# A capped expert layer: outputs added into three totals, the shared expert placed earlier, the choice made in halves

### What does this kernel compute?

```python
# layer 0: E = 64 experts, K = 6 a token, at most CAP = 128 tokens an expert
scores = softmax(xf @ gate_w.T)
_, idx = top_k(scores + gate_b, K)
weights = take_along_axis(scores, idx)
xb = zeros((E, CAP, D)).at[se, pos].set(xf[tok], mode='drop')     # pos: rank of the token in its expert
h = silu(einsum('ecd,eid->eci', xb, w1)) * einsum('ecd,eid->eci', xb, w3)   # I = 176
yb = einsum('eci,edi->ecd', h, w2)
y = zeros_like(xf).at[tok].add(yb[se, pos] * weights * (pos < CAP))
z = silu(xf @ ws1.T) * (xf @ ws3.T) @ ws2.T                        # shared expert, 352 wide
x = x + y + z
# layer 1: K = 8 out of 4 of 8 groups, no cap, weights normed to 2.5; shared expert 128 wide
```

### Which lines change?

In the capped layer:

- The table of tokens is kept by token alone (64 columns instead of 128). The scores are written to HBM behind each token's normed row, and a gather brings 320 numbers a row instead of 256; the block's output is multiplied by its own expert's score as it leaves PSUM.
- The scatter writes no row of its own for each choice: it adds into row `tok` of one of three totals (`y00`, `y01`, `y02`, block number modulo 3). An adding scatter waits for the one before it on the same total. Empty slots add into rows of their own behind the totals.
- The combination adds three totals, four tiles at a time.
- Of the shared expert's 12 units (first products, gate) 7 are in the routing, 3 ahead of the expert blocks, 2 behind them.
- 16 buffers of expert weights, filled during the routing, in place of 8.

In both layers the routing's loops are unrolled, one turned copy is read by everything, the choice is made for tiles 0 to 7 and then 8 to 15, and expert stage and combination are one program. In the uncapped layer all 4 shared units are in the routing.

```diff
-           "y0": ([T * K0, D], F32)
+           **{f"y0{n}": ([T + P, D], F32) for n in range(NSUM)}          # NSUM = 3
-    R = 8
+    R, XR = 16 if capped else 8, 4
+    UNITS = NSB * NG
+    FIRST, SECOND = (2, 7) if capped else (2, 4)
...
 # routing, TensorE
+                    for m in range(FIRST):
+                        units(m)
+                    pe.wait_ge(rs("hs"), FIRST)
+                    for n in range(2):
+                        for k in range(K):
+                            pe.wait_ge(rs("oh"), K * n + k + 1)
+                            for ranks, w in ((psl, ltrib), (pst, onesb)):
+                                mm = pe.matmul(ranks[:, HN * n:HN * n + HN, :], w[:, :], oh[:, HN * n:HN * n + HN, k, :], start=(k == 0), stop=(k == K - 1))
                     mm.then_inc(rs("ranks"), 1)
+                    for m in range(FIRST, SECOND):
+                        units(m)
...
 # experts, GpSimd
                     def rows(b):
                         j, n = b % R, b // R
                         if n:
-                            g.wait_ge(xs("xb", j), 16 * n)
-                            g.wait_ge(xs("xb_used", j), n)
+                            g.wait_ge(xs("yb", b % 2), (b - R) // 2 + 1)
+                            if capped:
+                                g.wait_ge(xs("y_added", (b - R) % NSUM), 16 * ((b - R) // NSUM + 1))
...
                     def outputs(b):
-                        j, n = b % R, b // R
+                        s, n = b % NSUM, b // NSUM
                         g.wait_ge(xs("yb", b % 2), b // 2 + 1)
-                        g.indirect_dma_start(out=y, out_offset=bass.IndirectOffsetOnAxis(ap=dest[:, b:b + 1], axis=0), in_=yb[:, j, :],
-                                             in_offset=None, bounds_check=T * K - 1, oob_is_err=False).then_inc(xs("y_stored", j), 16)
+                        if n:
+                            g.wait_ge(xs("y_added", s), 16 * n)
+                        g.indirect_dma_start(out=totals[s], out_offset=bass.IndirectOffsetOnAxis(ap=dest[:, b:b + 1], axis=0), in_=yb[:, b % R, :],
+                                             in_offset=None, compute_op=ALU.add).then_inc(xs("y_added", s), 16)
...
 # experts, VectorE
-                        v.tensor_copy(yb[:, j, :], psyy[u][:, 0:D]).then_inc(xs("yb", u), 1)
+                        if capped:
+                            v.tensor_scalar(yb[:, j, :], psyy[u][:, 0:D], xb[:, j, bass.ds(R * p + j + D, 1)], None, ALU.mult).then_inc(xs("yb", u), 1)
...
 # behind the blocks, VectorE
+                    for t in range(NT):
+                        if t % 2 == 0 and t // 2 < len(LATE):
+                            shared_gated(v, LATE[t // 2], pgu[1])
+                        v.wait_ge(xs("out"), t + 1)
+                        v.tensor_tensor(X[:, t, :], X[:, t, :], pso[t % 4][:, 0:D], ALU.add).then_inc(xs("x_added"), 1)
+                    for g in range(NG) if capped else ():
+                        xg = X[:, 4 * g:4 * g + 4, :]
+                        v.wait_ge(xs("yg", g % RB), 16 * NSUM * (g // RB + 1))
+                        for s in range(NSUM):
+                            v.tensor_tensor(xg, xg, yg[:, g % RB, s, :, :], ALU.add).then_inc(xs("summed"), 1)
+                        for t in range(4 * g, 4 * g + 4):
+                            v.bn_stats(e["stats"][:, t, :], X[:, t, :]).then_inc(xs("next_bn"), 1)
```

More of the change, by code:

```diff
@@ L247, in stage_mla @@
         oT = sb("oT", [P, 2, 8, P])
-        NCL = 16
-        clear = sb("clear", [P, T * K0 * D // (P * NCL)])
-        y_clear = d["y0"].rearrange("(n p r) d -> n p (r d)", n=NCL, p=P)
+        NCL = 2
+        clear = sb("clear", [P, (T + P) * D // (P * NCL)])
+        y_clear = [d[f"y{layer}{n}"].rearrange("t d -> (t d)").rearrange("(m p f) -> m p f", m=NCL, p=P)[m]
+                   for layer in range(1) for n in range(NSUM) for m in range(NCL)]
         psk = ps("psk", [P, 4, 512])
@@ L1064, in stage_moe @@
     NSB = len(SBW)
-    xn, y = d[f"xn{layer}"], d[f"y{layer}"]
-    R = 8
+    xn = d[f"xn{layer}"]
+    totals = [d[f"y{layer}{n}"] for n in range(NSUM)] if capped else None
+    y = None if capped else d["y1"]
+    R, XR = 16 if capped else 8, 4
+    UNITS = NSB * NG
+    FIRST, SECOND = (2, 7) if capped else (2, 4)
     with st.ctx:
+        tok, dest = sb("tok", [P, NB_], U32), sb("dest", [P, NB_], U32)
+        ebrow = sb("ebrow", [1, NB_], U32)
+        gslot = None if capped else sb("gslot", [P, NT, K], U32)
+        ws13, ws2 = sb("ws13", [P, KD, 2, SI]), sb("ws2", [P, NSB, D])
@@ L1082, in stage_moe, with expert_weights @@
+        w2all = None if capped else sb("w2all", [P, E, D])
+        w13 = sb("w13", [P, R, KD, sum(CW)]) if capped else None
+        w2 = sb("w2", [P, R, NHB, D]) if capped else None
+        if not capped:
+            oh, sc = sb("oh", [P, NT, K, E], BF16), sb("sc", [P, NT, E])
+        x = Stage(nc, f"m{layer}x")
+        xs = x.sem
         r = Stage(nc, f"m{layer}r")
         rs = r.sem
+        def expert_weights(sp, b, j):
+            sp.dma_start(w13[:, j].rearrange("p k i -> p (k i)"), d[f"m{layer}_w13"][bass.ds(b, 1)].rearrange("o p n -> (o p) n")).then_inc(xs("w", j), 16)
+            if capped:
+                sp.dma_start(w2[:, j, 0, :], d[f"m{layer}_w2"][bass.ds(b, 1), 0:P].rearrange("o p d -> (o p) d")).then_inc(xs("w", j), 16)
+                sp.dma_start(w2[HB0:HB0 + I0B, j, 1, :], d[f"m{layer}_w2"][bass.ds(b, 1), P:I0].rearrange("o p d -> (o p) d")).then_inc(xs("w", j), 16)
@@ new lines, in shared_products, with shared_silu @@
+        def shared_products(pe, m, gate, up):
+            g, n = m // NSB, m % NSB
+            for k2, out in enumerate((gate, up)):
+                for k in range(KD):
+                    mm = pe.matmul(out[0:SBW[n]], ws13[:, k, k2, P * n:P * n + SBW[n]], xnT[:, k, GT * g:GT * g + GT],
+                                   start=(k == 0), stop=(k == KD - 1))
+            mm.then_inc(rs("gu"), 1)
+        def shared_silu(a, m, gate):
+            a.wait_ge(rs("gu"), m + 1)
+            if m >= 2:
+                a.wait_ge(rs("hs"), m - 1)
+            w = SBW[m % NSB]
+            a.activation(sgs[0:w, m % 2, :], gate[0:w], ACT.Silu).then_inc(rs("sgs"), 1)
@@ L1112, in stage_moe @@
             atb = r.sb("atb", [P, HQ, NA], F16)
[L1113 to L1117, removed]
+            psT = [r.ps(f"psT{n}", [P, 512]) for n in range(2)]
             psl = r.ps("psl", [P, NT, E])
@@ L1121, in stage_moe, with gate_up @@
             table = psc[:, 0:8, :].rearrange("p t e -> p (t e)")[:, 0:NA]
+            def gate_up(m):
+                if m != FIRST:
+                    q = (psl, pst)[m % 2]
+                    return [q[:, 8 * n:8 * n + 8, :].rearrange("p t e -> p (t e)") for n in range(2)]
+                return [psT[n][:, :] for n in range(2)]
             def by_scalar(n):
-                return capped or n % ACT3 == ACT3 - 1
+                return n % 3 != 2 if capped else n % 3 == 2
             def act_count(n):
-                return n if capped else n // ACT3
+                return sum(by_scalar(i) for i in range(n))
             LOADS = [(gw[:, :, :], d[f"m{layer}_gw"]), (gb[:, :], d[f"m{layer}_gb"].partition_broadcast(P)),
@@ L1144, in _ @@
                     sp.dma_start(ws2[:, :, :], d[f"m{layer}_ws2"]).then_inc(rs("shared"), 16)
[L1145 to L1150, removed]
+                    for t in range(NT):
+                        sp.wait_ge(rs("xr"), t + 1)
+                        sp.dma_start(xn[P * t:P * t + P, 0:D], xr[:, t % XR, :]).then_inc(rs("xr_stored", t % XR), 16)
@@ new lines, in _ @@
+                    if capped:
+                        for j in range(R):
+                            expert_weights(sp, j, j)
+                    else:
+                        sp.dma_start(w2all[:, :, :], d["m1_w2"].rearrange("e f d -> f e d")).then_inc(rs("w2all"), 16)
+                    if capped:
+                        sp.wait_ge(rs("scores"), 2)
+                        sp.dma_start(xn[:, D:D + E].rearrange("(t p) e -> p t e", p=P), sc[:, :, :]).then_inc(rs("scores_stored"), 16)
+                        sp.wait_ge(rs("scores_stored"), 16)
@@ L1151, in _, with turn @@
+                    for j in range(XR):
+                        sp.wait_ge(rs("xr_stored", j), 16 * (NT // XR))
+                    sp.wait_ge(rs("shared"), 32)
                     if not capped:
-                        sp.dma_start(w2all[:, :, :], d["m1_w2"].rearrange("e f d -> f e d")).then_inc(rs("shared"), 16)
-                    sp.wait_ge(rs("shared"), 32 if capped else 48)
+                        sp.wait_ge(rs("w2all"), 16)
                 @block.tensor
                 def _(pe):
-                    def logits(p, u):
+                    def turn(t):
+                        pe.wait_ge(rs("xr"), t + 1)
+                        if t >= 2:
+                            pe.wait_ge(rs("xnT"), t - 1)
+                        for k in range(KD):
```

(129 more changed lines are left out.)

353 lines of the change are left out of this document (144 added, 209 removed).

### What does the profiler show before the change?

One profiled execution on the slowest core, in us unless ns is written; L12 is line 12 of the kernel. 1 busy time (PEld: TensorE's weight loads), 2 busy tenths in 40 slices (PEclk: granted clock), 3 DMA queues, 4 the chain that ended last, 5 costly groups with the idle time before them and its releaser, 6 DMA issues. The chain is left out here.

```text
span 2529.0 us, 40086 instructions
## 1 busy us (share of the span) xinstructions
PE 1946.5 (77%) x11338; PEld 1327.9 (53%) x11339; DVE 1596.9 (63%) x3459; ACT 1052.6 (42%) x3039; POOL 1204.2 (48%) x999
## 2 busy tenths in 40 slices
PE   5699967888887646998868999778635899998410
PEld 5378833343433232775436888567521777776200
DVE  6599818999999867334846777455579333332643
ACT  1367627656574234442027777433215222222000
POOL 1488606766666501774004555255300544453576
PEclk9699988999999955999969999899855899999755
DMA  7211213303030012885421111000040889899333
GB/s 214 79 67 74 99 33 133 108 27 121 14 134 1 0 59 77 264 253 159 126 67 31 35 31 31 27 2 1 26 154 1 255 277 275 276 260 225 104 115 106
DMA packets 163386, 274.38 MB, mean 108 GB/s; under 512 B 28674, under 2 KB 95339, under 8 KB 163060
## 3 DMA queue, kind: packets, MB, share of 16 engines
q1 hardware_dynamic: 108788, 186.31, 23.4%
q0 software_dynamic: 24320, 58.81, 8.9%
q10 hardware_dynamic: 30144, 27.62, 3.2%
HBM read 223.03 MB, written 56.90 MB: 111 GB/s over the span
## 5 line engine op out<-in xcount | busy, mean ns | idle before, releaser
L982 POOL TENSOR_TENSOR b_h<-b_h,b_bcb 128x1024 f32<-128x1024 f32 x128 | 301.8, 2358 | 151.4 <-DVE b_h L1020 150.8
L1406 POOL DMA_INDIRECT m1x_xb<-scratch_xn,m_tok x192 | 181.5, 945 | 334.9 <-PE m1x_psx L1433 166.9
L838 PE MATMUL b_psy<-b_h,ident 128*128 128x512 f32 x512 | 255.0, 625 | 75.2 <-POOL b_h L982 75.1
L1020 DVE TENSOR_TENSOR_SCAN b_h<-b_dA,b_pbx 128x1024 f32<-128x1024 f32 x128 | 292.6, 2286 | 4.4
L1504 DVE TENSOR_TENSOR m1x_hT<-m1x_sg,m1x_psh 128x128 f32<-128x128 f32 x192 | 55.3, 288 | 260.0 <-ACT m1x_sg L1475 260.0
L1444 PE MATMUL m1x_psh<-m1x_xe,m1x_w 128*128 128x128 f32 x1536 | 209.3, 280 | 10.7 <-DMA m1x_w<-in_m_w 10.6
L838 PEld LDWEIGHTS b_psy<-b_h,ident 128*128 128x128 f32 x512 | 94.7, 196 | 218.8 <-POOL b_h L982 130.4
L940 ACT ACTIVATE b_dA<-b_delta,b_A 128x504 f32<-128x504 f32 x256 | 166.8, 706 | 92.9 <-DVE b_h L1020 88.0
L1444 PEld LDWEIGHTS m1x_psh<-m1x_xe,m1x_w 128*128 128x128 f32 x1536 | 190.3, 195 | 15.4 <-DMA m1x_w<-in_m_w 7.2
L1014 DVE TENSOR_TENSOR b_pbx<-b_pdx,b_bcb 128x1024 f32<-128x1024 f32 x128 | 157.6, 1231 | 51.1 <-ACT b_pdx L924 45.1
L1768 POOL TENSOR_TENSOR x_s<-x_s,x_rs 128x1024 f32<-128x1024 f32 x64 | 121.1, 1893 | 133.7 <-DVE x_rs L1935 133.6
(11 more groups left out here) (421 smaller groups left out, 4590.4 us busy)
## 6 DMA issues: line engine op xcount, KB each, us to landing
m1x_w<-in_m_w SPq DMA_DIRECT2D x192, 256.0 KB, 4.4
b_bcb<-scratch_bc_rows SPq DMA_DIRECT2D x64, 512.0 KB, 4.8
scratch_y<-m1x_yb ACTq DMA_DIRECT2D x192, 128.0 KB, 4.2
m0x_w<-in_m_w SPq DMA_DIRECT2D x64, 368.0 KB
scratch_y<-a_clear SPq DMA_DIRECT2D x16, 768.0 KB, 3.2
m0c_yg<-scratch_y SPq DMA_DIRECT2D x16, 768.0 KB, 4.6
a_c<-in_ctxT SPq DMA_DIRECT2D x16, 512.0 KB, 3.7
m0x_w<-in_m_w SPq DMA_DIRECT2D x64, 128.0 KB
```

Of the source, the lines that this page charges most:

```text
L838: mm = pe.matmul(psy[:, k % 2, :], ident[:, :], h[:, u % HB, j, :], start=False, stop=(nq == NQ - 1 and j == CQ - 1))
L982: q.tensor_tensor(hs, hs, bcb[:, 1, CQ * nq:CQ * nq + CQ], ALU.mult).then_inc(sem("hc"), 1)
L1020: v.tensor_tensor_scan(h[:, u % HB].rearrange("p j n -> p (j n)"), dA[:, u % DB].rearrange("p j n -> p (j n)"), pbx[:, :, :].rearrange("p ...
L1406: g.indirect_dma_start(out=xb[:, j, :], out_offset=None, in_=xn, in_offset=bass.IndirectOffsetOnAxis(ap=tok[:, b:b + 1], axis=0)).then_inc ...
```

### What were the times without the change?

| | |
|---|---|
| median of 3 runs | 2524.7 us (2523.28 to 2529.2) |
| the profiled execution's own time | 2530.89 us |
| its span | 2529.0 us |
| granted TensorE clock, mean | 0.879 |
| capped layer: routing, experts, combination | 891 to 994, 994 to 1188, 1188 to 1285 us |
| uncapped layer: routing, experts, combination | 1820 to 1965, 1965 to 2352, 2352 to 2529 us |

### What did the forecast say?

TensorE was taken to bound the capped expert blocks and GpSimd's gathers the uncapped end. Terms of -36, -4, +3 and -1 sum to -38 us, giving 2487 us, 8 in 10 between 2462 and 2518.

### What happened to the run time?

Run time went down by 2.4%.

The kernel with the change takes 2465.3 us (2463.4 to 2466.2, 4 runs) where the one before takes 2525.7 us (2523.3 to 2529.2, 4 runs): a ratio of 0.9759, 95% interval 0.9742 to 0.9776, so 60 us less.

What follows compares the result with a forecast made beforehand.

Steps and rivals of the forecast that it cites:

- The combination shrinks by 36 us: Capped layer, behind the expert blocks: ten units moved out and plain additions for weighted ones leave some 61 of 97 us, -36.
- The remainder: Capped combination after the change: 29 + 8 us of products, 15 us of additions, about 7 us of statistics, some 61 with waits.
- 29 + 8 us: Capped combination: TensorE's time left there, 29 us of second products and 8 us for two first-product units.
- the starting figure of 97 us: Capped combination before the change: taken as 97 us, TensorE busy for 72 and VectorE for 81.
- The routing gains 4 us: Capped layer's routing: seven units fill idle TensorE time; with the narrower table and choice by halves, -4 us.
- seven units delay the table: Capped routing: a delay of a few microseconds, about what the narrower table and the choice by halves give back.
- The start of the experts costs 3 us net: Ahead of the capped experts: three units, 12 us, displace about 6 us of idleness; fewer loop rounds return part, +3.
- The three units' 12 us: Ahead of the capped experts: three shared units of 12 us displace about 6 us of start-up idleness.
- The uncapped layer gains 1 us: Uncapped layer's end, bounded by GpSimd's 128 gathers: choice by halves gains some 4 us, late weights cost about as much, -1.
- the 4 us set against the choice by halves: Uncapped layer: weights worked out late cost about as much as the some 4 us the choice by halves gains.
- The strongest way to the other side: Capped blocks: adding scatters over about 9 us hold them up; 14 us ends near 2590 us, 10 near 2510; slower overall 0.12.

### Why was the prediction right, and where it was off?

It forecast 2487 us (2462 to 2518) and faster with 0.84; measured was 2465.3 us, inside the range near its lower end, and a gain of 60 us where 38 were forecast.

**The main cause** is the capped layer's combination, from the last block's output to the next layer's first norm: 102.4 us before, 52.3 us after. Two engines each had a chain of over 70 us in it, and the change shortened both. With the shared expert's units alone put back behind the blocks the stretch took 86.7 us and the kernel 2493.3 us; with the six weighted additions a tile (with their smaller reads) and the work on the weights alone put back, 88.9 us and 2507.5 us; with both, 97.7 us and 2503.9 us. So with neither part the stretch is 97.7 us; the early shared expert alone brings it to 88.9 us, the totals alone to 86.7 us, 9 and 11 us, and both together to 52.3 us, 45 us. Some of this is paid back in other stretches. The kernel with both parts put back is about 39 us slower than the kernel after, and still 26 us faster than the one before that ran beside it, by the rest of the change.

Point by point:

- *The combination shrinks by 36 us (right mechanism, size too small: 50.1).* Two terms were mis-sized. The remainder was put at 61 us and is 52.3. The second products and the last two units were taken as 29 + 8 us from their busy time before, at a mean granted clock of 0.82, with the last second products at 0.50 while TensorE waited for VectorE. In the kernel after, at a clock of 1.00, the two units and 16 outputs end 28.3 us after the last block (1176.2 to 1204.5 us), and the second products are busy for 22.0 us. And the starting figure of 97 us left out 5.4 us: it began at 1188 us, 4.0 us behind the last block's output, and ended at 1285 us, 1.4 us short of the next norm.
- *The routing gains 4 us (9.8 measured).* The table's part was undersized: its first matmul to its last went from 29.3 to 20.1 us. The table is built from one pair of one-hot matrices for each of the 96 combinations of token tile and choice; VectorE wrote a column block in all 96 before and in 32 after. That seven units delay the table by about what the rest of the change gives back holds: from the norm to the table's first matmul it is 61.3 us with all units put back behind the blocks, 67.2 us in the kernel after and 66.7 us before. Each moved unit thus costs 0.8 us in the routing against 3.4 us behind the blocks. What the choice by halves, the unrolled loops and the single turned copy bring one by one was not separated.
- *The start of the experts costs 3 us net (3.0 measured, but the steps to it were not so, and the size is luck).* The three units' 12 us were to displace some 6 us of idle start, and fewer rounds of the loop to return part of the rest. From the first gather to the first turned row it is 14.6 us instead of 5.9, then 178.5 us to the last output instead of 184.2. With all units put back behind the blocks it is 3.7 and 186.4 us: again 190.1 us in all, so the rest of the change returned nothing here on balance, and the units displaced 9 us. Of the 7.9 us by which the blocks took longer without them, 2.1 us had gone by at the first output (7.6 us after the first turned row, against 5.5) and 5.8 us came later, where TensorE waited for gathered rows. The prediction had TensorE as the bound of the blocks and no term for GpSimd, which needs 3.18 us a block where TensorE needs 2.76 to 2.79: without the early units TensorE catches up with it before the 64 blocks are done.
- *The uncapped layer gains 1 us (6.8 measured).* Its end is bounded by the 128 gathers, as the prediction had it: 165 us from the first to the last before, 163 us after. The late work on the weights did not cost the 4 us set against the choice by halves: VectorE waits for gathered rows for 78.7 us there, which leaves room for it. The routing gave 3.8 us, the rest is small.
- *The strongest way to the other side, adding scatters that land too late for three totals, did not occur.* The prediction allowed 9 us from issue to landing. With each adding scatter waiting for the one before, they followed each other every 5.0 us in the mean, and the kernel took 2591.3 us. With plain scatters in their place the kernel took 2467.3 us and the blocks the same time within 1 us. Single landings reached 10.3 us in the kernel with the shared expert back behind the blocks (median 5.8), so three totals are enough, without much to spare for the slowest landing. The Trainium skill, "DMA: Bandwidth & Descriptors", section "Rules for kernel authors", says that nothing holds the bytes between an accumulating DMA's read and its write, and that the earlier DMA's semaphore must be waited for; it is the reason for the waits on each total. No run here leaves such a wait out.

What stays open: the 5 us by which the profiled execution of before lies over its median can't be placed in a stage. The 4.7 us by which the combination with both parts put back stays below the one before are the wait ahead of it: VectorE begins its work on the weights 0.6 us after its last output's start instead of 6.3 us, and takes 1.0 us longer from there. How much of that wait is the landing of the last scatter and how much the barrier itself is only estimated (3.7 us and 1.4 us).

### What carries over to other kernels?

Where two engines both fill a stretch, taking work off one of them brings little (9 to 11 us here) and off both brings far more (45 us): price the pair, not each. A unit of TensorE work moved from a stretch that TensorE sets (3.4 us each) into a routing in which TensorE was busy for 29.8 of 68 us cost a quarter of that. Read the cost of matmuls that will move from rows at the clock at which they will run: the same 96 products were busy for 28.8 us at a mixed clock and for 22.0 us at full clock. Put the stretch's ends at the instructions that bound it: 5.4 us were lost here between a stretch's round figures and those instructions. And where two engines need nearly the same time a block, price both: with the three units gone from the front of the blocks TensorE caught up with GpSimd, and 12 us of products taken away gave back 3 us.

### What did the runs show of the hardware?

**An adding scatter costs GpSimd 1.58 us, a plain one of the same 128 rows of 1 KB 0.98 us.** Although TensorE sets the blocks, GpSimd is the slower of the two in the kernel after: gather, adding scatter and 0.3 us ahead of each come to 3.18 us, against 2.79 us a block (178.5 / 64). GpSimd's order of time shows the pace, and the tail behind the last output at 1176.2 us:

```profile
1150.63 1.58 POOL L1515 DMA_INDIRECT scratch_y<-m0x_yb,m_dest  x1 [0.31 <-issue]
1152.52 0.99 POOL L1506 DMA_INDIRECT m0x_xb<-scratch_xn,m_tok  x1 [0.30 <-issue]
1153.81 1.58 POOL L1515 DMA_INDIRECT scratch_y<-m0x_yb,m_dest  x1 [0.30 <-issue]
...
1187.01 1.55 POOL L1515 DMA_INDIRECT scratch_y<-m0x_yb,m_dest  x1 [0.30 <-issue]
1188.87 1.55 POOL L1515 DMA_INDIRECT scratch_y<-m0x_yb,m_dest  x1 [0.30 <-issue]
```

With plain scatters the last one starts at 1176.9 us. The 12 us of lag cost nothing only because gathers are issued 12 blocks ahead of the scatters and 27 us of shared outputs stand before the first use of the totals; where the weighted additions came sooner, 6.8 us of it surfaced. The gathers' lead is used up by the end: the last one starts 11 us before the last output, and 31 us before it with plain scatters.

**An adding scatter also lands later.** Behind the blocks, where no gathers are in flight, the first read of the totals waits for the last scatter. It was issued 3.5 to 4.0 us after that scatter's start in the five kernels that add, and 2.4 us after it in the one with plain scatters.

**After a wait of 1.5 us for rows TensorE's granted clock fell for some 10 us.** This is the kernel with all shared units behind the blocks, around the wait that ended at 1109.97 us; TensorE is busy for the whole of the second stretch, at a clock of 0.76 and with 53 matmuls in place of the 66 that it does at full clock. The third row is a stretch of the kernel after, where TensorE did not wait.

```profile
1103.00:1113.00 10.00, 8.49 (x52) 6.58 (x52) 2.74 (x9) 2.78 (x9) 8.17 (x7) 0.90 1.05 271
1113.00:1123.00 10.00, 10.00 (x53) 7.81 (x53) 3.16 (x9) 2.24 (x7) 8.17 (x7) 0.76 0.90 212
```
```profile
1117.00:1127.00 10.00, 10.00 (x66) 7.43 (x64) 3.46 (x10) 3.33 (x11) 7.90 (x7) 1.00 1.03 279
```

Waits of 0.3 to 0.6 us later in the same blocks left the clock at 1.00. So a late row costs more than its wait. How the 5.8 us lost behind the first output divide between waits (3.0 us from 1083 to 1163 us) and clock was not separated further.
